# Two sets of copies of the attention sums, divisions later, and a new order of the first projections

**Profile.** The page is one execution under the profiler, slowest core; times in us unless marked ns, Lnnn a source line. Parts: engine busy times, 40 slices in busy tenths (PEclk is TensorE's granted clock), DMA queues, the critical chain, the costliest instruction groups (busy, mean ns, idle before and its releaser), DMA issues.

```text
span 3003.9 us, 42625 instructions; the slowest of 8 cores (2982.3 to 3003.9 us)
## 1 busy us (share of the span) xinstructions
PE 2843.6 (95%) x15194; PEld 1304.6 (43%) x15194; DVE 1349.2 (45%) x1790; ACT 908.2 (30%) x986; POOL 178.9 (6%) x339
## 2 busy tenths in 40 slices
PE   3999998886899999999999999999999999999999
PEld 2444444442344444444444444444444444444444
DVE  5333333356653344345533356334343446334474
ACT  4689888976311111111111110111111111111110
POOL 0000000010111000000000000111000000000000
PEclk8999999997999999999999999999999999999999
DMA  7011122142575455556445568655455446455574
GB/s 164 15 23 23 26 37 36 30 104 45 130 129 89 66 103 102 98 95 144 95 95 97 101 147 197 125 75 77 81 102 96 95 95 144 95 99 101 103 160 134
DMA packets 107065, 283.47 MB, mean 94 GB/s; under 512 B 29168, under 2 KB 46704, under 8 KB 87152
## 3 DMA queue, kind: packets, MB, share of 16 engines
q0 software_dynamic: 47984, 202.20, 38.5%
q1 hardware_dynamic: 58880, 78.55, 8.6%
HBM read 439.63 MB, written 34.73 MB: 158 GB/s over the span
## 4 chain that ended last, share of the span: by engine, by line
PE 83%; DMA 6%; DVE 6%; issue 3%; ACT 2%; SPq 0%; DVEq 0%; ACTq 0%; POOLq 0%
PE ps_f L1199 55%; PE ps_f L1231 14%; PE ps_f L583 5%; PE ps_f L652 4%; PE ps_f L550 2%; DMA dend<-rden 2%; DMA rb<-dend 1%; ACT pbuf L742 1%; DMA mat<-bsp 1%; PE ps_f L498 1%; DMA raw<-w 1%; DVE sO L883 1%; DVE lnacc L141 1%; DVE sE L882 1%; PE ps_f L484 1%
## 5 line engine op out<-in xcount | busy, mean ns | idle before, releaser
L1199 PE MATMUL ps_f<-mat,wsum 128*128 128x512 bf16 x5760 | 1259.1, 380 | 10.9 <-DVE mat L1443 7.8
L1199 PEld LDWEIGHTS ps_f<-mat,wsum 128*128 128x128 bf16 x5760 | 563.7, 98 | 694.6 <-issue 18.5
L742 ACT ACTIVATE pbuf<-ps_f,cneg 128x1024 bf16<-128x1024 f32 x512 | 548.1, 1116 | 117.0 <-PE ps_f L550 110.9
L1199 PE MATMUL ps_f<-mat,raw 128*128 128x512 bf16 x2304 | 509.0, 379 | 0.0
L1231 PE MATMUL ps_f<-mat,raw 128*128 128x512 bf16 x2048 | 444.5, 380 | 3.7 <-DMA raw<-w 3.7
L583 PE MATMUL ps_f<-pbuf,v_sb 64*128 64x512 bf16 x2048 | 330.8, 389 | 66.2 <-DVE sO L883 64.1
L1199 PEld LDWEIGHTS ps_f<-mat,raw 128*128 128x128 bf16 x2304 | 225.4, 98 | 271.9
L1231 PEld LDWEIGHTS ps_f<-mat,raw 128*128 128x128 bf16 x2048 | 200.7, 98 | 247.4 <-issue 7.7
L1506 DVE TENSOR_TENSOR c2buf<-ps_f,c2buf 128x512 f32<-128x512 f32 x72 | 49.8, 691 | 508.6 <-PE ps_f L1199 508.6
L1341 ACT ACTIVATE btile<-ps_f,sh_sb 128x512 bf16<-128x512 f32 x64 | 44.1, 689 | 599.9 <-PE ps_f L1199 599.9
L550 PE MATMUL ps_f<-q_sb,k_sb 64*128 64x512 bf16 x1024 | 209.0, 390 | 12.3 <-ACT pbuf L742 9.3
(11 more groups left out here) (146 smaller groups left out, 1809.9 us busy)
## 6 DMA issues: line engine op xcount, KB each, us to landing
raw<-h POOLq DMA_DIRECT2D x128, 1024.0 KB, 11.1
raw<-w POOLq DMA_DIRECT2D x128, 256.0 KB, 4.0
raw<-w POOLq DMA_DIRECT2D x16, 1024.0 KB, 12.5
bsp<-btile SPq DMA_DIRECT2D x60, 256.0 KB, 12.2
mat<-bsp SPq DMA_DIRECT2D x8, 1920.0 KB, 13.2
xr<-xtm SPq DMA_DIRECT2D x16, 512.0 KB, 11.3
rb<-dend SPq DMA_DIRECT2D x64, 128.0 KB, 3.2
xres<-xst POOLq DMA_DIRECT2D x32, 256.0 KB, 5.4
```

Of the source, the lines that this page charges most:

```text
L742: sc.activation(pbuf[:, (it % 6) * 1024:(it % 6 + 1) * 1024], ps_f[:, (it % 2) * 1024:(it % 2 + 1) * 1024], AF.Exp, bias=cneg[:, u:u + 1]) ...
L1199: ins = t.matmul(dst, wt[:, k * 128:(k + 1) * 128], mat[:, k * 512:(k + 1) * 512], start=(start and k == 0), stop=(k == NP - 1), skip_grou ...
```

**Timings so far.**

| | us |
|---|---|
| median of the runs (3015.61, 3015.93, 3334.24) | 3015.93 |
| the profiled execution | 3005.43 |
| its span on the slowest core (core 1) | 3003.9 |
| start, to the first exp | 102.2 |
| the 32 blocks, first exp to the last copy | 655.4 |
| from the last copy to the feed-forward part | 36.1 |
| feed-forward part | 2210.2 |

**Task.**

```
    q = jnp.einsum('bsd,hde->bhse', x, wq) + bq          # k and v alike
    scores = jax.nn.softmax(jnp.einsum('bhse,bhte->bhst', q, k) * scale, axis=-1)
    att = jnp.einsum('bhst,bhte->bhse', scores, v)
    att = att.transpose(0, 2, 1, 3).reshape(b, s, h * e)
    return att @ wo.T + bo
...
    h = jax.nn.silu(_tlin(x, w1_w, w1_s)) * _tlin(x, w2_w, w2_s)
    h = jax.nn.gelu(_tlin(h, h1_w, h1_s), approximate=False)
    h = jax.nn.gelu(_tlin(h, h2_w, h2_s), approximate=False)
    return _tlin(h, w3_w, w3_s)
...
    x = x + _L0_attn_ref(_layernorm(x, axis=-1), ...)
    x = x + _L0_ffn_ref(_layernorm(x, axis=-1), ...)
```

**Modification.**

1. `sE` and `sO` become two each, used by turns; the new ones lie on free room, for which `lnacc` of the first half moves to the place of the second half of the transposed x. The copy of block I waits for the division of block I - 2.
2. The division of block I - 2 stands in step 8 of block I, not in step 1: 22 iterations behind its copy. The reciprocals are taken in step 10, not in step 7 (in the last block still in step 7, with the division of the block before in its step 15).
3. Output items don't start before iteration 410 (403 before). By the planner the eight of them end at iterations 416, 425, 434, 443, 452, 461, 470 and 479 (before: 409, 418, 427, 436, 445, 454, 463, 472), the two `"l"` items at 485 and 489 (478, 482), and the layer norm begins behind the exp of iteration 495 (488).
4. In the start one projection follows each transpose from the sixth on (`start_order`), and q and k are evicted by DVE (`tensor_scalar`) in place of ACT.

```diff
-    sE = at("sE", 167936, 512, F32)
-    sO = at("sO", 169984, 512, F32)
+    sE = [at("sE0", 167936, 512, F32), at("sE1", 159744, 512, F32)]
+    sO = [at("sO0", 169984, 512, F32), at("sO1", 165888, 512, F32)]
...
-    lnacc = [at("lnacc0", 159744, 2048, F32), at("lnacc1", 147456, 2048, F32)]
+    lnacc = [at("lnacc0", 195584, 2048, F32), at("lnacc1", 147456, 2048, F32)]
...
-    first_of = [(0, 1), (2, 3), (4,), (5,)]
+    start_order = {5: [("qk", 0)], 6: [("qk", 1)], 7: [("v", 0)], 8: [("v", 1)], 9: [("qk", 2)],
+                   10: [("qk", 3)], 11: [("v", 2)], 12: [("v", 3)], 13: [("qk", 4)],
+                   14: [("v", 4)], 15: [("v", 5)]}
...
-        o_not_before = 24 * TC + 19
+        o_not_before = 25 * TC + 10
+        def recip_at(I):
+            return 7 if I == NB - 1 else 10
...
-                        if c == 7 and I >= 1:
+                        if c == recip_at(I) and I >= 1:
                             den_rep(I - 1)
...
                         transposes(c)
-                        if c >= 8:
-                            v_chunk(c - 8)
-                        if c % 4 == 3:
-                            for x in first_of[c // 4]:
+                        for kind, x in start_order.get(c, ()):
+                            if kind == "qk":
                                 first_qk(x)
+                            else:
+                                v_chunk(x)
...
-                        sc.activation((q_sb if w == "q" else k_sb)[:, blk_ * 512:(blk_ + 1) * 512],
-                                      pbank(4 + x % 2), AF.Identity, scale=QS,
-                                      bias=(bqs if w == "q" else bks)[:, 0:1]).then_inc(sem["qe"], 1)
...
+                        v.tensor_scalar((q_sb if w == "q" else k_sb)[:, blk_ * 512:(blk_ + 1) * 512],
+                                        pbank(4 + x % 2), QS, (bqs if w == "q" else bks)[:, 0:1],
+                                        ALU.mult, ALU.add).then_inc(sem["qe"], 1)
...
-                        if b >= 6:
-                            keep_v(2 * b - 12)
-                            keep_v(2 * b - 11)
+                        for c in (2 * b - 5, 2 * b - 4):
+                            for kind, x in start_order.get(c, ()):
+                                if kind == "qk":
+                                    keep_qk(x)
+                                else:
+                                    keep_v(x)
...
-                        if I >= 1:
-                            v.wait_ge(sem["ml"], 2 * I)
-                        v.tensor_copy(sE, pbank(4)).then_inc(sem["ev"], 1)
-                        v.tensor_copy(sO, pbank(5)).then_inc(sem["ev"], 1)
+                        if I >= 2:
+                            v.wait_ge(sem["ml"], 2 * (I - 1))
+                        v.tensor_copy(sE[I % 2], pbank(4)).then_inc(sem["ev"], 1)
+                        v.tensor_copy(sO[I % 2], pbank(5)).then_inc(sem["ev"], 1)
...
-                        if c == 1 and I >= 2:
+                        if c == 8 and I >= 2:
                             divide(I - 2)
...
-                        if c == 7 and I >= 1:
+                        if c == recip_at(I) and I >= 1:
                             recip(I - 1)
+                        if I == NB - 1 and c == TC - 1:
+                            divide(I - 1)
...
-                    divide(NB - 2)
                     keep_block(NB - 1)
```

More of the change, by code:

```diff
@@ L730, in _ @@
                             keep_t(2 * b - 3)
-                        if b >= 3 and b % 2 == 1:
-                            for x in first_of[(b - 3) // 2]:
-                                keep_qk(x)
                     for it in range(NS):
@@ L815, in keep_v, with keep_qk @@
                                      ).then_inc(sem["vev"], 1)
+                    def keep_qk(x):
+                        w, blk_ = qk0[x]
+                        v.wait_ge(sem["bqs"], 2)
+                        v.wait_ge(sem["qp"], x + 1)
+                        v.tensor_scalar((q_sb if w == "q" else k_sb)[:, blk_ * 512:(blk_ + 1) * 512],
+                                        pbank(4 + x % 2), QS, (bqs if w == "q" else bks)[:, 0:1],
+                                        ALU.mult, ALU.add).then_inc(sem["qe"], 1)
                     def squares(y):
@@ L856, in _ @@
                             newton(b - 1)
-                        if b >= 6:
-                            keep_v(2 * b - 12)
-                            keep_v(2 * b - 11)
-                    newton(7)
-                    v.wait_ge(sem["qe"], 4)
-                    squares(norms[0])
-                    squares(("nk", 0, 0))
-                    for c in range(4, 9):
-                        keep_v(c)
+                        for c in (2 * b - 5, 2 * b - 4):
[4 more added lines that the diff above has]
+                                    keep_v(x)
+                    newton(7)
+                    for c in range(11, TC):
+                        for kind, x in start_order[c]:
+                            if kind == "qk":
+                                keep_qk(x)
+                            else:
+                                keep_v(x)
+                        if c == 11:
+                            v.wait_ge(sem["qe"], 4)
+                            squares(norms[0])
+                            squares(("nk", 0, 0))
+                    keep_v(6)
+                    keep_qk(5)
+                    keep_v(7)
                     first_max(0)
-                    keep_v(9)
-                    first_max(1)
                     v.wait_ge(sem["qe"], 6)
                     squares(("nk", 0, 1))
-                    for c in range(10, 14):
+                    keep_v(8)
+                    first_max(1)
+                    for c in range(9, 13):
                         keep_v(c)
                     first_max(2)
-                    keep_v(14)
-                    keep_v(15)
+                    for c in range(13, TC):
+                        keep_v(c)
                     v.memset(vones[:, 64:128, 1, :], 1.0).then_inc(sem["vone"], 1)
```

24 lines of the change are left out of this document (11 added, 13 removed).

**After the run.** Change in run time: -1.4%.

The changed kernel took 2973.27 us (median; 2967.93 to 2974.35), the kernel before 3015.77 us beside it: a ratio of 0.9859, with a 95% interval of 0.9839 to 0.9878, so 42.5 us or 1.4% less. The prediction was 2980 us in a range of 2957 to 3003. The profiled execution took 2974.35 us; its span is 2972.8 us on core 3, where the slowest core of before was core 1 with 3003.9. Medians here leave out executions in which a whole die ran at a lower clock.

The account below looks back on a forecast made before the run. TensorE was taken to bound the kernel, idling 64.1 us for VectorE's copies. Terms 8.7 + 14.5 + 20.2 - 7.8 gave 35.6 us less, 3015.93 to about 2980 us, range 2957 to 3003.

Parts of the forecast that it names:

- Term A: Start, up to the first exp: one projection after each transpose saves 8.7 us, bounds 3 to 10.
- The ring: Start: DVE waits for projection, transpose, normalisation and its own next statistics in a circle, costing 8.7 us a group; chance 0.06.
- Term B: Blocks 1 to 23: division waits for the broadcast nearly go, saving 14.5 us, bounds 12 to 17.
- The sign for this term: Blocks 1 to 23: PE's wait for the copies was to fall from 64.1 to some 30 us.
- Term C: Blocks 24 to 29, with the output items: 137.24 us become 117.0, saving 20.2, bounds 12 to 24.
- late division: Blocks 24 to 29: one division behind item 2 may wait for its broadcast, priced at 2.5 us.
- second rival: Output part: a broadcast taking 16.5 us makes divisions late, about 18 us less gain, 2999 us; chance 0.20.
- Term D: Block 30 to the last copy: later layer norm lengthens 49.7 us to 57.5, 7.8 more, bounds 4 to 11.
- No copy waits: Blocks up to 29: side items don't hold the copies, so no copy waits any more; 2955 us, chance 0.10.
- second sort: Late copies with no division near: DVE first evicts and squares a side projection; PE waited 2.79 us; not removed.
- Nothing: Attention blocks: side items were the cause all along, B and C are nought, time 3016 us; chance 0.04.
- Slower: Start: DVE's waits become circular, five groups at 8.7 us cost 44 us, time 3033 us; chance 0.06.

Follow-up runs that it names:

- late reciprocals: The changed kernel with the reciprocals taken at the 14th iteration of a block instead of the 10th: 2971.6 us, the kernel before 3000.7 beside it.
- tails behind: The changed kernel with squares or layer-norm sums of side items that end near a copy issued behind that copy: 2953.2 us, the kernel before 3000.6.
- applications behind: The changed kernel with side-item sums behind copies, output items six iterations earlier, two layer-norm applications ahead of block 30's copy, the rest later: 2944.7 us, before 3002.9.
- second comparison: The changed kernel unaltered, timed again beside the kernel before on another chip: 2964.4 us against 2999.8.
- evictions on ScalarE: The changed kernel with the first six projections' evictions given back from VectorE to ScalarE, the new order on TensorE kept: 2965.6 us, before 3000.6.
- attention alone: The kernel before with only second buffers, later reciprocals and division, and later output items, the start left as it was: 2978.6 us, before 3000.7.

**Why the prediction was right, and where its terms were off.**

**Term A**, -8.7 us: the first exp came 9.8 us earlier on the slowest cores and 9.6 in the mean, inside the bounds of 3 to 10. The ring did not form: DVE's waits are 1.6 us at most for a V product and 2.6 for one of q or k. The 5.24 us for which PE idled ahead of a projection are gone; what it still waits for before the first exp, up to 4.64 us, stands ahead of transposes.

**Term B**, -14.5: blocks 0 to 23 took 455.2 us on core 3 (547.6 - 92.4) where core 1 took 468.5 before, so -13.3; -12.4 in the mean. The steps held one by one: 18.3, 18.3 and 19.4 us were forecast for the blocks at 197, 490 and 408 us, and they took 19.00, 17.80 and 19.10; the block that was to keep 21.45 took 21.40. The prediction's mean of 2.1 us for a wait hides how uneven they were: 4.66 of the 64.1 us lay in the block at 490.62, and the longest two, 12.18 and 8.87, in blocks 29 and 31, which belong to terms C and D. The first of them stood behind the division of the earlier trace rows:

```profile
691.11 0.61 PE L583 MATMUL ps_f<-pbuf,v_sb 64*128 64x512 bf16 x2 [12.18 <-DVE sO L883]
```

The sign for this term, a sum of waits of some 30 us, was missed: 37.6 are left. Seven waits of 1.5 to 5.0 us make 21.7 of them; the others, 0.2 to 1.5 us in nearly every block, come to 15.9, and no term had counted those.

**Term C**, -20.2: 137.24 became 114.60, -22.6 (mean -19.6). Block 29, which held the wait of 12.18 us, went from 32.49 to 19.71 us. Item 0 was put at 2.5 us of wait and measured 2.83. The 2.5 us for a late division were wrong, and they are what the term was off by: no wait for the broadcast of the kind of the earlier trace rows is left in blocks 24 to 29. The 16.5 us of the earlier trace rows did not come back here, and the late reciprocals show that for the copies even ten iterations do. That was the second rival's cause, and it falls.

**Term D**, +7.8: 49.69 became 59.42, +9.7 (mean +9.4). The step that was mis-sized is block 30, put at 17.5 us "as the first block does", with 3.8 of delay and 1 for the clock: 22.3. It took 26.60. Its delay was right (3.90). What the 17.5 left out is in the row of ACT, where the waits are for the scores, and in that of PE:

```profile
669.91 1.11 ACT L740 ACTIVATE pbuf<-ps_f,cneg 128x1024 bf16<-128x1024 f32 x1 [3.62 <-PE ps_f L560]
...
674.72 4.20 ACT L740 ACTIVATE pbuf<-ps_f,cneg 128x1024 bf16<-128x1024 f32 x4 [2.42 <-PE ps_f L560]
680.64 6.14 ACT L740 ACTIVATE pbuf<-ps_f,cneg 128x1024 bf16<-128x1024 f32 x6 [1.71 <-PE ps_f L560]
686.63 1.09 ACT L745 ACTIVATE lnv<-lnv 128x1024 f32<-128x1024 f32 x1
...
673.22 1.02 PE L638 MATMUL ps_f<-lnacc,ones_f 128*128 128x512 f32 x2
```

The two `"l"` items now end at iterations 485 and 489, both in this block (before, one of them in block 29). Each brings four float32 products, here 1.02 to 1.56 us for two, and the scores behind them come late: 2.42 and 1.71 us of waits that no term holds, since C had counted its blocks without such an item too. The two functions of ScalarE (1.09 and 1.06) also lie inside the 26.60, not behind it. So from the block's start to the refinement 24.5 us were forecast (22.3 and twice 1.12) and 26.9 passed. The 1 us for the clock was about right: in tails behind, at full clock on all eight cores and with a wait of 0.82, the block takes 22.1, so the longer wait and the clock cost 4.5 us together; the wait is 3.1 of that, which leaves 1.4 for the clock. Behind it the refinement started at 689.04 and the last copy ended 32.6 us later, where 33 were forecast. That the copy of block 30 would itself stand behind the layer norm was not in the prediction:

```profile
696.66 0.61 PE L593 MATMUL ps_f<-pbuf,v_sb 64*128 64x512 bf16 x2 [5.03 <-DVE sO L900]
```

It cost the sum nothing, since DVE bounds that stretch, but it held what could be gained there, as applications behind shows.

**Sum.** -35.6 was forecast for the span. The spans fell by 31.1 from core 1 to core 3 and by 34.9 in the mean over the cores (2995.5 to 2960.6), and by the second comparison the times by 35.4. The mechanisms held, but for the work that D left out, and that the sum fits so closely is partly luck: on these two cores C fell by 2.4 us more than forecast and D grew by 1.9 more, and in the mean the terms come to -32.2, with 2.8 more behind them where nothing was to change. The forecast of 2980 came out 6.7 us high because in the first comparison the times fell by 42.5 us, more than the spans: the sum was taken off the median of before, which stood 10.5 us above its own profiled execution, while the changed kernel's median stands 1 us below its own. In the four later comparisons before ran at 3000 to 3003 us. Why it ran at 3013 to 3016 in the first is not settled. The 60 us that the prediction took for the least that can be told from no change were too many: the interval here tells 42.5.

**The other rivals.** "No copy waits" (2955) did not happen to this kernel: 37.6 us of them stayed. In tails behind, where side items' arithmetic was moved, 8.8 of them went, which shows the second sort of the earlier trace rows as the cause of those; 4.2 more, the wait of 5.03 less the 0.82 left in applications behind, belong to the layer norm, and the many small waits no run takes apart. "Nothing" and "Slower" fell with the first rows above.

The Trainium skill's rule that ScalarE is closer to PSUM and VectorE to SBUF ("Advanced Engine Details and Errata", TRN2 Errata, The Read-Write Bubble) agrees in sign with 0.69 us for such an eviction on ScalarE against 0.75 on VectorE; the time of evictions on ScalarE shows nothing of it.

**What to carry to other kernels.**

In an engine's row of instructions what matters is what stands ahead of the instruction that another engine waits for: list it, and move everything behind that the waiting engine does not need. The second buffer paid here by letting an instruction move to another place in the row; lengthening the transfer's allowance ahead of the same place mostly moved the wait along (27.1 and 69.5 us became 48.4 and 42.2). A phase that starts later because of such a move should be priced with the work that moves into it, as the layer norm's sums did into block 30, and with what it then holds up.

**What the runs showed of the hardware.**

The same wait had three prices. Block 26 has a wait of 2.82 to 2.83 us in each of the executions of the attention part, and it took 22.40 in the changed kernel (the fifth window of the first section) and, in late reciprocals, in attention alone and in the second run of the changed kernel, by one window of each:

```profile
587.90:608.70 20.80, 17.43 (x156) 8.53 (x154) 11.62 (x19) 17.12 (x18) 2.17 (x4) 1.00 0.33 103
```

```profile
591.10:614.40 23.30, 19.92 (x156) 9.20 (x153) 11.62 (x19) 17.15 (x17) 2.17 (x4) 0.85 0.31 92
```

```profile
581.30:604.70 23.40, 20.02 (x156) 9.08 (x152) 11.62 (x19) 17.19 (x18) 2.17 (x4) 0.85 0.34 92
```

The instructions are the same; the clock stayed at 2.4 GHz throughout, or fell to 1.2 GHz for a short or a longer part of the block, and the length moved by 0, 1.6 or 2.5 us. Eight cores of one execution differ in this: in the first profile of the changed kernel block 26 took 20.75 to 20.76 on five cores, 22.45 on one and 23.3 to 23.4 on two. A fixed price of 1.7 us for each long wait, as in the prediction, is thus right in the mean at best: over the eight cores it was 0.9 us for this block in that execution and 2.0 in the second run of the changed kernel.

The clock also fell in a block that has no long wait. In tails behind, where block 1 waits 2.2 us, three cores kept the full clock in block 1 and all three fell in block 11, where the waits for copy, item and exp are under 1 us each; the five cores that fell in block 1 were at full clock there. In the changed kernel three cores kept the full clock in both. Block 11 in tails behind and in the changed kernel, on the core that each profile is of:

```profile
294.10:315.00 20.90, 18.86 (x152) 9.25 (x154) 5.36 (x9) 17.02 (x17) 0.00 (x0) 0.92 0.06 8
```

```profile
297.00:316.30 19.30, 17.26 (x153) 8.76 (x154) 5.37 (x10) 17.05 (x18) 0.00 (x0) 1.00 0.03 6
```

What decides it no run here tells.
